# A fifth pair of weight buffers in a one-core routed feed-forward kernel, with tables and row loads issued earlier

## The chip, the cores and the metric

One core of a Trainium2 chip runs the whole kernel. The metric is device time in microseconds (us) of one launch; lower is better.

## The reference

For 8 sequences of 100 tokens with 512 features (800 tokens in all):

```python
# stage 1: each sequence b against its own context c[b] (722 x 512)
n  = layernorm(x)                                  # 8 x 100 x 512
x1 = n @ c.T                                       # 8 x 100 x 722
x  = x + (gelu_tanh(x1) * x1) @ c
# stage 2: 16 experts, each token goes to the one with the largest logit
h  = layernorm(x).reshape(800, 512)
logits = h @ router_w                              # 800 x 16
e  = argmax(logits); w = sigmoid(logits[e])
y  = gelu(h @ w1[e] + b1[e]) @ w2[e] + b2[e]       # w1: 512 x 1024, w2: 1024 x 512 per expert
out = x + w * y
```

All is fp32. The weights of one expert are 4 MB, those of all sixteen 64 MB; the context, which is read in two layouts, is some 24 MB.

## The kernel before

**Stage 1** walks over the 8 sequences. Two halves of one tile, `area`, hold the context of sequences b and b+1 in both layouts (even b in the first half). TensorE multiplies, transposes and computes the logits of sequence b-1 beside sequence b. For each sequence GpSimd scatters the finished rows (512 features, gate, mean, inverse root, output row number; `ROW` = 528 numbers) by indirect DMA into `rows` in DRAM, sorted by expert with a fixed capacity for each. When the last sequence is counted, each expert's list is padded with blank rows by four indirect DMAs (`s_pad`).

**Stage 2** works in units of 32 rows of one expert. A unit is a `first_layer` on TensorE (32 products of 256 columns, L409), a bias (L730) and Gelu on the other engines, a `second_layer` (64 products of 128 columns, L420), and `finish` on VectorE (L748, with the table copy L745), after which GpSimd scatters the rows to the output (L916). Three units are in flight: TensorE's order is first layer of j, transpose of the tokens of j+1 (L428, which waits for VectorE's `next_tokens`, L714), second layer of j-1. Gelu of unit j waits for the second layer of unit j-1.

This run has 32 units (1024 products at L409, 32 each). Units 0 to 3 are the head: the first rows of experts 0 to 3, known since sequence 5. The rest follows expert by expert from tables that VectorE works out (`units_of`, `plan`, `unit_tables`). From the reference's inputs the order is: units 4 and 5 for expert 0, 6 for expert 1, 7 for expert 2, 8 to 11 for expert 3, 12 for expert 4, 13 for 5, 14 for 6, then 2, 1, 3, 1, 2, 2, 2, 3 and 1 units for experts 7 to 15. TensorE's loop runs four rounds with four slots each; a slot's code is a unit with new weights and then an inner loop for further units of the same expert, which is jumped over where there is none.

**Weights.** `W1` and `W2` have four slots; expert e uses slot e % 4. SyncE loads a pair of matrices as four halves of 1 MB (L249). Sixteen halves come ahead of the loop, in the order W1, W1, W2, W2 of expert 0, then of 1, 2 and 3; `EARLY` says how many go out after which sequence of stage 1 (14 in all), the last two follow the first row loads. In the loop, the W1 of a slot is loaded again once the last first layer of its expert is done (`s_hp`), W2 one second layer later (`s_y`).

**Rows.** Unit 4 takes rows that SyncE loads with `load_first` (L284). Units whose number within an expert is higher take rows from `load_extra` (L230), which GpSimd issues on its own queue after the pads have landed and the tables are there (`s_eof`). Unit 5, the second unit of expert 0 in the loop, is the first such unit.

**SyncE's order after stage 1** is:

```python
sp.wait_ge(s_att, NB)                  # stage 1's last product
... rows and s_pad[0] landed
load_first(0, SLOTS, U, s_first[0])    # 4 DMAs, L284
load_weights(4 * SLOTS - sum(EARLY))   # 2 halves
sp.wait_ge(s_pad[1], 16)
load_first(SLOTS, 2 * SLOTS, 0, s_first[1])
... b2 of experts 4 to 15, 4 DMAs (L300); pads 2 and 3
load_first(2 * SLOTS, E, 0, s_first[2])
... the loop
```

## Time and profile before

| | |
|---|---|
| median of 3 runs | 294.36 us (292.44 to 294.53) |
| the profiled execution: its time | 294.75 us |
| the profiled execution: span from first to last instruction | 292.8 us |
| TensorE busy | 242.3 us (83% of the span) |
| VectorE, GpSimd, ScalarE busy | 120.6, 74.1, 32.4 us |
| moved by DMA | 100.93 MB, mean 345 GB/s |
| mean granted TensorE clock | 0.951 of full speed |

A busy TensorE is one that has products in flight, at whatever clock it is granted. GB/s tells more than the DMA share: many small packets fill the share and move little. SPq is SyncE's sequencer, which issues DMAs.

### The profile page before, as it was taken

The numbers are of one execution on the slowest core, as the hardware profiler recorded it, in microseconds if no ns is written. First come the engines' busy times: TensorE is split into PE (matmuls) and PEld (weight loads), VectorE is DVE, ScalarE is ACT, GpSimd is POOL, SyncE is SP. The second block draws the span as 40 slices with busy tenths as digits, with TensorE's granted clock in tenths as the row PEclk, the third lists the DMA queues.
The fourth block names the chain that finished last, engine by engine and source line by source line (L and its number), as shares of the span: only waits on it lengthen the run. The fifth ranks groups of instructions, "written<-read, shape, count | busy, mean of one in ns | idle before, by whom it ended". The sixth has DMA issues, their size and how long they took to land.

```text
span 292.8 us, 9809 instructions
## 1 busy us (share of the span) xinstructions
PE 242.3 (83%) x3767; PEld 172.5 (59%) x3768; DVE 120.6 (41%) x425; ACT 32.4 (11%) x76; POOL 74.1 (25%) x99
## 2 busy tenths in 40 slices
PE   0899999999999999973976399789799697797950
PEld 0769587686776845651753267567576464465640
DVE  3034344453443447631351135545355353363430
ACT  0410111110111102010010001011011000010100
POOL 2402032031222513633243102221212211212220
PEclk9999999999999997799695979999999999999996
DMA  6999899999999999769999999879999999999910
GB/s 239 382 381 355 287 318 384 374 338 380 355 407 384 355 361 422 286 204 250 180 315 293 405 413 388 309 294 423 424 422 421 423 422 420 424 424 421 420 78 8
DMA packets 22149, 100.93 MB, mean 345 GB/s; under 512 B 4099, under 2 KB 7815, under 8 KB 12913
## 3 DMA queue, kind: packets, MB, share of 16 engines
q1 hardware_dynamic: 18336, 94.35, 85.9%
q0 software_dynamic: 3648, 6.03, 6.5%
q8 instruction: 14, 0.23, 0.3%
q10 hardware_dynamic: 144, 0.27, 0.3%
q14 instruction: 7, 0.05, 0.1%
HBM read 95.93 MB, written 5.14 MB: 345 GB/s over the span
## 4 chain that ended last, share of the span: by engine, by line
PE 64%; DMA 17%; issue 8%; SPq 3%; DVE 3%; POOL 2%; DVEq 1%; POOLq 0%
PE bank L340 15%; PE bank L347 14%; PE bank L420 14%; PE bank L409 14%; DMA W<-in_w 9%; DMA area<-rows 3%; SPq L249 2%; DMA out<-area,out_at 2%; DMA rows<-area,pad_at 2%; PE bank L428 2%; PE bank L355 2%; PE bank L325 1%; PE bank L331 1%; DMA xs<-in_x 1%; POOL rows L908 1%
## 5 line engine op out<-in xcount | busy, mean ns | idle before, releaser
L409 PE MATMUL bank<-W,area 128*32 128x256 f32 x1024 | 68.2, 406 | 25.3 <-issue 18.0
L420 PE MATMUL bank<-W,area 128*32 128x128 f32 x2048 | 66.1, 284 | 1.2 <-DVE area L748 1.2
L409 PEld LDWEIGHTS bank<-W,area 128*32 128x32 f32 x1024 | 34.3, 115 | 48.6 <-issue 28.1
L420 PEld LDWEIGHTS bank<-W,area 128*32 128x32 f32 x2048 | 57.0, 114 | 6.3 <-DVE area L748 1.4
L916 POOL DMA_INDIRECT out<-area,out_at x32 | 31.3, 979 | 112.6 <-DVE area L748 108.1
L340 PEld LDWEIGHTS bank<-xnT,area 128*128 128x128 f32 (+1 forms) x384 | 45.0, 195 | 4.7 <-issue 4.6
L347 PE MATMUL bank<-area,hidT 128*100 128x512 f32 (+1 forms) x96 | 46.8, 601 | 0.0
L340 PE MATMUL bank<-xnT,area 128*128 128x100 f32 (+1 forms) x384 | 45.5, 281 | 1.3 <-issue 1.3
L724 DVE STREAM_TRANSPOSE area<-bank 128x256 f32<-128x256 f32 x32 | 14.4, 450 | 59.3 <-PE bank L409 56.2
L516 ACT ACTIVATE area<-area 128x256 f32<-128x256 f32 x32 | 13.3, 416 | 152.2 <-PE bank L420 144.5
L866 POOL DMA_INDIRECT rows<-row,pos x8 | 8.6, 1070 | 49.1 <-DVE pos L594 41.4
L347 PEld LDWEIGHTS bank<-area,hidT 128*100 128x100 f32 (+1 forms) x96 | 13.7, 167 | 10.0 <-issue 10.0
L428 PEld LDWEIGHTS bank<-con,area 128*128 128x128 f32 x33 | 4.8, 144 | 19.8 <-issue 19.7
L428 PE MATMUL bank<-con,area 128*128 128x128 f32 x33 | 11.4, 344 | 5.1 <-DVE area L714 5.1
L550 DVE TENSOR_TENSOR hidT<-hidT,bank 128x300 f32<-128x300 f32 x16 | 7.4, 464 | 19.5 <-ACT hidT L488 19.5
L714 DVE TENSOR_SCALAR area<-area 128x128 f32 (+1 forms) x28 | 9.7, 347 | 12.0 <-DMA area<-rows 9.9
L730 DVE TENSOR_TENSOR area<-area,b1s 128x256 f32<-128x256 f32 x32 | 13.6, 424 | 1.1 <-DVE area L724 0.2
L748 DVE SCALAR_TENSOR_TENSOR area<-bank,area 128x128 f32 (+1 forms) x28 | 9.8, 351 | 8.3 <-issue 6.2
L488 ACT ACTIVATE hidT<-bank 128x300 f32<-128x300 f32 x16 | 6.7, 421 | 56.8 <-PE bank L340 56.8
L230 POOL DMA_DIRECT2D area<-rows x12 | 8.4, 703 | 11.5 <-issue 11.5
L854 POOL TENSOR_TENSOR row<-ve_t,con 100x4 f32<-100x4 f32 x8 | 8.4, 1052 | 9.6 <-DVE ve_t L536 9.6
L325 PE MATMUL bank<-con,xs 100*128 100x100 f32 x32 | 4.5, 265 | 7.1 <-DVE xs L544 7.1
(110 smaller groups left out, 149.3 us busy)
## 6 DMA issues: line engine op xcount, KB each, us to landing
W<-in_w SPq DMA_DIRECT2D x64, 1024.0 KB, 15.4
area<-in_ctx_main SPq DMA_DIRECT2D x8, 1280.0 KB
area<-in_ctxT_a SPq DMA_DIRECT2D x8, 768.0 KB, 9.5
area<-in_ctxT_b SPq DMA_DIRECT2D x8, 676.0 KB, 8.7
xs<-in_x SPq DMA_DIRECT2D x8, 200.0 KB
area<-in_ctx_rest SPq DMA_DIRECT2D x8, 160.0 KB
area<-rows POOLq DMA_DIRECT2D x12, 66.0 KB, 8.1
xs<-in_b SPq DMA_DIRECT2D x4, 192.0 KB, 10.9
```

Source lines behind the costliest of these rows:

```text
L340: last = nc.tensor.matmul((p_xa, p_xb)[part][0:n, T * c:T * c + T], ctxTs[b % 2][part][:, k, P * c:P * c + n], xnT[:, k, :], start=(k == 0 ...
L347: last = nc.tensor.matmul(p_att[0:T, :], hidT[0:CW[c], c, :], cxs[b % 2][0:CW[c], c, :], start=(c == 0), stop=(c == SC - 1))
L409: last = nc.tensor.matmul(p_h[U * q:U * q + U, 0:FQ], curT[:, U * k:U * k + U], mine, start=(k == 0), stop=(k == KD - 1), tile_position=(0 ...
L420: last = nc.tensor.matmul(p_y[U * q:U * q + U, 0:DQ], hT[:, U * c:U * c + U], W2[:, slot, c, DQ * q:DQ * q + DQ], start=(c == 0), stop=(c ...
L428: nc.tensor.transpose(p_blk[:, 0:P], cur, ident).then_inc(s_blk, 1)
L516: nc.scalar.activation(hT, h_pre, ACT.Gelu).then_inc(s_act, 1)
L714: nc.vector.tensor_scalar(cur, mine[:, 0:DQ], mine[:, DQ + 1:DQ + 2], mine[:, DQ + 2:DQ + 3], ALU.subtract, ALU.mult).then_inc(s_next, 1)
L724: nc.vector.transpose(h_pre, p_h[:, 0:FQ]).then_inc(s_hT, 1)
L730: nc.vector.tensor_tensor(view, view, bias.unsqueeze(3).to_broadcast([P, 2, Q, U]), ALU.add).then_inc(s_hb, 1)
L748: nc.vector.scalar_tensor_tensor(out=y_out[:, at, :].rearrange("p o d -> p (o d)"), in0=p_y[:, 0:DQ], scalar=mine[:, DQ:DQ + 1], in1=mine[ ...
L866: nc.gpsimd.indirect_dma_start(rows, bass.IndirectOffsetOnAxis(ap=pos[b % RB][:, :], axis=0), row[:, b % RB, :], None, bounds_check=last_r ...
L916: nc.gpsimd.indirect_dma_start(out_q, bass.IndirectOffsetOnAxis(ap=out_at[:, r:r + 1], axis=0), y_out[:, r, :], None, bounds_check=last_ou ...
```

## The change

A fifth pair of buffers is added for expert 0 alone: `W1x` is a tile of its own, `W2x` lies in the first half of `area`, which is free once sequence 6 is through. Experts 1 to 15 then use the four slots in turn, expert e slot (e-1) % 4. The second weights of the last slot move into `late`, a tile that also holds small tiles of stage 1 (`rw`, `xnT`, `hidT`, `tT`, `row`), so they can be loaded only when these are done with.

Twenty halves come ahead of SyncE's loop: W1 of experts 0, 1, 2, 3, then W2 of 1 and 2, W2 of 0, W2 of 3, W1 of 4, W2 of 4. Twelve go out during stage 1 (`EARLY`), two after sequence 6, two after the first row loads, two after the loads of `b2`, two once `late` is free.

On TensorE the matrices of the tables (L449 to L451) move ahead of unit 2's first layer; on VectorE `plan` moves ahead of unit 1 and `unit_tables` to just behind the finish of unit 0. SyncE issues the first two `load_extra`, behind two weight halves, and then both remaining `load_first`; GpSimd issues the other `load_extra` before the first output scatters. TensorE's loop now starts at expert 1, with expert 0's units 4 and 5 and the step to expert 1 written out ahead of it; in each round it steps through slots 1, 2, 3 and 0.

```diff
 
 
-EARLY = (0, 0, 1, 1, 1, 2, 4, 5)
+EARLY = (0, 0, 1, 1, 1, 2, 4, 3)
 
 C_ID, C_NH = 0, P
...
 
         W1 = sb("W1", [P, SLOTS, KD, F])
-        W2 = sb("W2", [P, SLOTS, KF, D])
+        W2 = sb("W2", [P, SLOTS - 1, KF, D])
+        W1x = sb("W1x", [P, KD, F])
...
 
-        rw, rwc = sb("rw", [P, KD, E]), sb("rwc", [P, KD, E])
+        late = [sb(f"late{i}", [P, KF // 2 * D]) for i in range(2)]
+        taken = [0, 0]
+        def work(shape, i):
+            n = math.prod(shape[1:])
+            taken[i] += n
...
-        tT = sb("tT", [P, KD, T])
-        row = sb("row", [T, RB, ROW])
+        xnT, hidT, tT = work([P, KD, T], 0), work([P, SC, T], 0), work([P, KD, T], 0)
+        row = work([T, RB, ROW], 1)
         bn_x, ag_x, ve_x, rs_x = sb("bn_x", [T, 6]), sb("ag_x", [T, 2]), sb("ve_x", [T, 1]), sb("rs_x", [T, 1])
...
-        prefix = part(E * E)[0:MAXU, :].rearrange("p (e n) -> p e n", e=E)
-        assert used <= 2 * (SC * D + KD * S)
+        used = [0, 0]
+        def part(n, i):
+            used[i] += n
+            assert used[i] <= SC * D + KD * S
+            return halves[i][:, used[i] - n:used[i]]
+        W2x = part(KF * D, 0).rearrange("p (k d) -> p k d", k=KF)
+        cur, curT = part(DQ, 0), part(KD * U, 0)
+        h_pre, hT = part(KF * U, 0), part(KF * U, 0)
...
-        b2q = sb("b2q", [Q, SLOTS, DQ])
+        b2q = work([Q, SLOTS, DQ], 0)
+        def second_half(slot, h):
+            n = KF // 2
+            if slot is None:
+                return W2x[:, n * h:n * h + n, :]
+            if slot == SLOTS - 1:
+                return late[h][:, :].rearrange("p (k d) -> p k d", k=n)
+            return W2[:, slot, n * h:n * h + n, :]
+        def first_half(slot, h):
+            n = KD // 2
+            return (W1x[:, n * h:n * h + n, :] if slot is None else W1[:, slot, n * h:n * h + n, :])
         ident, neg_half = con[:, C_ID:C_ID + P], con[0:T, C_NH:C_NH + 1]
         ones_f = con[:, C_ONE:C_ONE + P]
...
+            def both(half, slot, w, signals):
+                return [(half, slot, w, signals, 0), (half, slot, w, signals, 1)]
+            def first_weights(i):
+                return both(first_half, i, w1[i + 1], s_w1[i])
+            def second_weights(i):
+                return both(second_half, i, w2[i + 1], s_w2[i])
+            early_weights = iter(both(first_half, None, w1[0], s_w1x) + first_weights(0) + first_weights(1) + first_weights(2)
+                                 + second_weights(0) + second_weights(1) + both(second_half, None, w2[0], s_w2x)
+                                 + second_weights(2) + first_weights(3) + second_weights(3))
 
             def load_weights(n):
...
 
+            sp.wait_ge(s_att, NB - 1)
+            load_weights(2)
             sp.wait_ge(s_att, NB)
             for i in range(RB):
                 sp.wait_ge(s_row[i], 16 * len(range(i, NB, RB)))
             sp.wait_ge(s_pad[0], 16)
             load_first(0, SLOTS, U, s_first[0])
-            load_weights(4 * SLOTS - sum(EARLY))
-            sp.wait_ge(s_pad[1], 16)
+            load_weights(2)
+            for i in range(1, PADS):
+                sp.wait_ge(s_pad[i], 16)
+            sp.wait_ge(s_eof, 2)
+            for k in range(2):
+                load_extra(sp, k, s_extra[k])
             load_first(SLOTS, 2 * SLOTS, 0, s_first[1])
+            load_first(2 * SLOTS, E, 0, s_first[2])
...
                              ).then_inc(s_b2_rest, 16)
-            for i in range(2, PADS):
-                sp.wait_ge(s_pad[i], 16)
-            load_first(2 * SLOTS, E, 0, s_first[2])
+            load_weights(2)
+            sp.wait_ge(s_x1ps[1], NB)
+            sp.wait_ge(s_rwc, 1)
+            sp.wait_ge(s_tps, NB)
+            sp.wait_ge(s_lgps, NB)
+            sp.wait_ge(s_tops, NB)
+            sp.wait_ge(s_b2ps, 1)
+            load_weights(2)
+            def next_weights(s, before, first, second):
+                sp.wait_ge(s_hp, before)
+                load_half(first_half, s, first, s_w1[s], 0)
+                load_half(first_half, s, first, s_w1[s], 1)
+                sp.wait_ge(s_y, before + 1)
+                load_half(second_half, s, second, s_w2[s], 0)
+                load_half(second_half, s, second, s_w2[s], 1)
 
             sp.wait_ge(s_plan, 1)
-            with sp.Fori(1, E // SLOTS) as g:
+            rounds = (E - 1) // SLOTS
+            with sp.Fori(1, rounds) as g:
                 for s in range(SLOTS):
-                    before = sp.value_load(ends[0:1, bass.ds(SLOTS * g + (s - SLOTS), 1)],
-                                           min_val=SLOTS + s + 1, max_val=MAXU)
-                    one = bass.ds(SLOTS * g + s, 1)
-                    first, second = (w[one].rearrange("o p k f -> (o p) k f") for w in (w1, w2))
-                    sp.wait_ge(s_hp, before)
-                    load_half(W1[:, s], first, s_w1[s], 0)
-                    load_half(W1[:, s], first, s_w1[s], 1)
-                    sp.wait_ge(s_y, before + 1)
-                    load_half(W2[:, s], second, s_w2[s], 0)
-                    load_half(W2[:, s], second, s_w2[s], 1)
+                    before = sp.value_load(ends[0:1, bass.ds(SLOTS * g + (s + 1 - SLOTS), 1)],
+                                           min_val=SLOTS + s + 2, max_val=MAXU)
+                    one = bass.ds(SLOTS * g + (s + 1), 1)
+                    next_weights(s, before, *(w[one].rearrange("o p k f -> (o p) k f") for w in (w1, w2)))
+            for s in range(E - 1 - SLOTS * rounds):
+                e = SLOTS * rounds + s + 1
+                before = sp.value_load(ends[0:1, e - SLOTS:e - SLOTS + 1], min_val=SLOTS + s + 2, max_val=MAXU)
+                next_weights(s, before, w1[e], w2[e])
         @block.tensor
         def _(pe):
...
             transpose_tokens(0)
             transpose_x2(NB - 1)
-            first_layer(0, 0, 16)
+            first_layer(0, None, 16)
             transpose_tokens(1)
...
             transpose_tokens(2)
-            second_layer(0, 0, 16)
-            first_layer(2, 2, 16)
+            second_layer(0, None, 16)
             pe.wait_ge(s_tab, 16)
             pe.wait_ge(s_pos, NB)
             nc.tensor.matmul(p_rk[0:1, 0:MAXU], unit_f[:, 0:1], ident[0:MAXU, 0:MAXU], start=True, stop=False)
             nc.tensor.matmul(p_rk[0:1, 0:MAXU], unit_f[:, 1:2], packing, start=False, stop=True)
             nc.tensor.matmul(p_rk[0:1, 64:64 + EXTRA], unit_f[:, 2:3], picked[:, :], start=True, stop=True
                              ).then_inc(s_eofps, 1)
+            first_layer(2, 1, 16)
             transpose_tokens(3)
-            second_layer(1, 1, 16)
-            first_layer(3, 3, 16)
-            second_layer(2, 2, 16)
+            second_layer(1, 0, 16)
+            first_layer(3, 2, 16)
+            second_layer(2, 1, 16)
             transpose_tokens(4)
+            def end_of(e, least):
+                at = slice(e, e + 1) if isinstance(e, int) else bass.ds(e, 1)
+                return pe.value_load(ends[0:1, at], min_val=SLOTS + least + 1, max_val=MAXU)
+            def further(first, end, slot, loaded):
+                with pe.If(end > first + 1):
+                    with pe.Fori(first + 1, end) as j:
+                        first_layer(j, slot, None)
+                        transpose_tokens(j + 1)
+                        second_layer(j - 1, slot, loaded)
+            def change(first, slot, loaded, prior, was):
+                first_layer(first, slot, loaded)
+                transpose_tokens(first + 1)
+                second_layer(first - 1, prior, was)
             pe.wait_ge(s_plan, 1)
+            change(SLOTS, None, 16, SLOTS - 2, 16)
+            end = end_of(0, 0)
+            further(SLOTS, end, None, 16)
+            change(end, 0, 16, None, 16)
             with pe.Fori(0, E // SLOTS) as g:
                 loaded = pe.snap(16 * g + 16)
-                prior = pe.snap(16 * g + (g + 3) % 4 // 3 * 16)
-                first = pe.value_load(starts[0:1, bass.ds(SLOTS * g, 1)], min_val=SLOTS, max_val=MAXU - 1)
-                for s in range(SLOTS):
-                    at = bass.ds(SLOTS * g + s, 1)
-                    end = pe.value_load(ends[0:1, at], min_val=SLOTS + s + 1, max_val=MAXU)
-                    first_layer(first, s, loaded)
-                    transpose_tokens(first + 1)
-                    second_layer(first - 1, (s - 1) % SLOTS, loaded if s > 0 else prior)
-                    with pe.If(end > first + 1):
-                        with pe.Fori(first + 1, end) as j:
-                            first_layer(j, s, None)
-                            transpose_tokens(j + 1)
-                            second_layer(j - 1, s, loaded)
+                first = end_of(SLOTS * g, 0)
+                for s in range(SLOTS - 2):
+                    end = end_of(SLOTS * g + (s + 1), s + 1)
+                    further(first, end, s, loaded)
+                    change(end, s + 1, loaded, s, loaded)
                     first = end
-            second_layer(units(pe) - 1, SLOTS - 1, 16 * (E // SLOTS))
+                end = end_of(SLOTS * g + (SLOTS - 1), SLOTS - 1)
+                further(first, end, SLOTS - 2, loaded)
+                with pe.If(g < E // SLOTS - 1):
+                    first, end = end, end_of(SLOTS * g + SLOTS, SLOTS)
+                    change(first, SLOTS - 1, loaded, SLOTS - 2, loaded)
+                    further(first, end, SLOTS - 1, loaded)
+                    change(end, 0, pe.snap(loaded + 16), SLOTS - 1, loaded)
+            second_layer(units(pe) - 1, SLOTS - 2, 16 * (E // SLOTS))
 
         @block.scalar
         def _(act):
...
             pads()
             units_of()
+            plan()
             hidden_units(1)
             tokens(2)
             hidden_bias(1, slice(1, 2))
@@ -775,11 +856,10 @@
             dve.wait_ge(s_b2v, 1)
             residual_bias(slice(0, 1), head_of(0))
             finish(0, head_of(0))
+            unit_tables()
             dve.wait_ge(s_pre[3], 16)
             next_tokens(3, head_of(3))
-            plan()
             hidden_units(2)
-            unit_tables()
             tokens(3)
             hidden_bias(2, slice(2, 3))
             residual_bias(slice(1, 2), head_of(1))
...
             dve.wait_ge(s_first[1], 16 * Q)
             unit(SLOTS + 1, e5, before5, mine5, after5)
+            with dve.Fori(SLOTS + 2, 2 * SLOTS) as j:
+                unit(j, *unit_of(j))
             dve.wait_ge(s_b2_rest, 16 * Q)
-            with dve.Fori(SLOTS + 2, SLOTS + AHEAD - 1) as j:
-                unit(j, *unit_of(j))
             more_loads = dve.value_load(counts[0:1, 1:2], min_val=1, max_val=EXTRA - AHEAD)
             dve.wait_ge(s_first[2], 16 * Q)
             dve.wait_ge(s_more, 16 * more_loads)
...
                 apart()
             pool.wait_ge(s_eof, 2)
-            for k in range(2):
-                load_extra(pool, k, s_extra[k])
-            scatter_unit(1, 1, s_head_done)
             for k in range(2, AHEAD):
                 load_extra(pool, k, s_ahead)
-            scatter_unit(2, 2, s_head_done)
-            scatter_unit(3, 3, s_head_done)
+            scatter_unit(0, 0, s_head_done)
+            scatter_unit(1, 1, s_head_done)
             more_loads = pool.value_load(counts[0:1, 1:2], min_val=1, max_val=EXTRA - AHEAD)
             with pool.Fori(AHEAD, more_loads + AHEAD) as k:
                 load_extra(pool, k, s_more)
             pairs = pool.snap((pool.value_load(counts[0:1, 0:1], min_val=E, max_val=E + EXTRA) + 1) // 2)
+            for j in range(2, SLOTS):
+                scatter_unit(j, j, s_head_done)
             for r in range(2):
                 scatter_unit(SLOTS + r, SLOTS + r, s_done[r])
             with pool.Fori(1, pairs) as i:
```

`load_extra`, `transpose_tokens`, `unit` and the stage-1 code are unchanged. `change` and `further` are shown whole.

## Rows read from the trace of the kernel before

**Rows 1.** The page: granted clock and bytes in 40 slices of 7.32 us.
```profile
PEclk9999999999999997799695979999999999999996
...
GB/s 239 382 381 355 287 318 384 374 338 380 355 407 384 355 361 422 286 204 250 180 315 293 405 413 388 309 294 423 424 422 421 423 422 420 424 424 421 420 78 8
```

**Rows 2.** Stretches: busy us of each engine, granted clock, DMA share, GB/s.
```profile
121.00:124.90 3.90, 3.90 (x105) 2.75 (x97) 2.12 (x13) 0.42 (x1) 1.94 (x2) 1.00 0.53 198
...
138.00:145.00 7.00, 6.04 (x89) 4.57 (x93) 2.90 (x11) 0.42 (x1) 1.59 (x2) 0.52 1.20 179
...
183.40:193.50 10.10, 8.11 (x195) 5.75 (x194) 4.51 (x15) 0.83 (x2) 2.56 (x3) 1.00 0.73 258
193.50:280.30 86.80, 74.37 (x1811) 52.72 (x1810) 41.45 (x128) 7.50 (x18) 17.80 (x19) 1.00 1.00 418
```

**Rows 3.** TensorE's waits, 106 to 205 us: in total, times, longest.
```profile
PE bank L409 <- issue: 13.7, 9, 4.1
PE bank L428 <- DVE area L714: 5.1, 1, 5.1
```

**Rows 4.** TensorE's waits, 205 to 293 us.
```profile
PE bank L409 <- DMA W<-in_w: 7.3, 7, 1.7
```

**Rows 5.** The chain that ended last, 118 to 200 us: start, us, what.
```profile
121.01 5.74 DMA rows<-area,pad_at
...
128.45 9.12 DMA area<-rows
...
138.16 0.12 DVE area L714
...
139.40 3.64 PE bank L420 x64
143.04 2.64 PE bank L409 x32
...
152.29 4.08 issue
156.37 3.64 PE bank L409 x32
...
164.35 4.04 issue
...
185.36 1.55 issue
```

**Rows 6.** The same chain, 228 to 293 us.
```profile
238.26 26.81 DMA W<-in_w
```

**Rows 7.** TensorE in order of time, 117 to 132 us, idle before in brackets.
```profile
119.09 2.80 PE L420 MATMUL bank<-W,area 128*32 128x128 f32 x64
121.72 1.90 PE L409 MATMUL bank<-W,area 128*32 128x256 f32 x32
...
127.60 1.93 PE L420 MATMUL bank<-W,area 128*32 128x128 f32 x64
...
131.65 0.64 PE L409 MATMUL bank<-W,area 128*32 128x256 f32 x8 [1.86 <-issue]
```

**Rows 8.** Weight halves issued by SyncE from 85 to 94 us, and landing.
```profile
L249 SPq DMA_DIRECT2D W<-in_w x9: 432/486/2937, 85.2 to 92.2; - x9
...
DMA to landing us min/median/max: 13.9/22.9/32.6
```

**Rows 9.** The same from 127 to 129 us: the last two halves before the loop.
```profile
L249 SPq DMA_DIRECT2D W<-in_w x2: 418/424/430, 127.3 to 127.8; - x2
...
DMA to landing us min/median/max: 5.5/8.0/10.4
```

**Rows 10.** SyncE's issues in order of time.
```profile
131.13 6.85 SPq L300 DMA_DIRECT2D xs<-in_b  x4
138.09 4.96 SPq L284 DMA_DIRECT2D area<-rows  x4
```

**Rows 11.** SyncE's issues in order of time, 145.8 to 155 us.
```profile
145.91 8.28 SPq L249 DMA_DIRECT2D W<-in_w  x4
```

More of the change, by code:

```diff
@@ L1 @@
 from contextlib import ExitStack
+import math
 import numpy as np
@@ L115, in build @@
         W1 = sb("W1", [P, SLOTS, KD, F])
-        W2 = sb("W2", [P, SLOTS, KF, D])
+        W2 = sb("W2", [P, SLOTS - 1, KF, D])
+        W1x = sb("W1x", [P, KD, F])
         con = sb("con", [P, C_ALL])
-        rw, rwc = sb("rw", [P, KD, E]), sb("rwc", [P, KD, E])
+        late = [sb(f"late{i}", [P, KF // 2 * D]) for i in range(2)]
[3 more added lines that the diff above has]
+            taken[i] += n
+            assert taken[i] <= KF // 2 * D
+            flat = late[i][0:shape[0], taken[i] - n:taken[i]]
+            return flat.rearrange("p (a b) -> p a b", a=shape[1])
+        rw, rwc = work([P, KD, E], 0), work([P, KD, E], 0)
         b1s = sb("b1s", [P, E, KF])
@@ L142, in build @@
         done, spare, n_f = sb("done", [MAXU, E]), sb("spare", [MAXU, E]), sb("n_f", [MAXU, E])
-        n_i, ends, starts = sb("n_i", [MAXU, E], I32), sb("ends", [1, E], I32), sb("starts", [1, E], I32)
+        n_i, ends = sb("n_i", [MAXU, E], I32), sb("ends", [1, E + 1], I32)
         left, room = sb("left", [MAXU, E]), sb("room", [MAXU, E])
@@ L245, in load_ctxT, with load_half @@
                 sp.dma_start(ctxTs[b % 2][part], (ctxT_a, ctxT_b)[part][b]).then_inc(s_ctxT[b % 2][part], 16)
-            def load_half(dst, src, signals, h):
-                n = dst.shape[1] // 2
-                sp.dma_start(dst[:, n * h:n * h + n], src[:, n * h:n * h + n]).then_inc(signals[h], 16)
-            early_weights = iter([(W[:, e], w[e], signal[e], h) for e in range(SLOTS)
-                                  for W, w, signal in ((W1, w1, s_w1), (W2, w2, s_w2)) for h in range(2)])
+            def load_half(half, slot, src, signals, h):
+                dst = half(slot, h)
+                n = dst.shape[1]
+                sp.dma_start(dst, src[:, n * h:n * h + n]).then_inc(signals[h], 16)
+            def both(half, slot, w, signals):
[7 more added lines that the diff above has]
+                                 + second_weights(2) + first_weights(3) + second_weights(3))
             def load_weights(n):
@@ L402, in first_layer @@
             def first_layer(j, slot, loaded):
+                W, signals = (W1x, s_w1x) if slot is None else (W1[:, slot], s_w1[slot])
                 pe.wait_ge(s_cur, j + 1)
@@ L405, in first_layer @@
                     if loaded is not None and k % 2 == 0:
[L406 removed]
+                        pe.wait_ge(signals[k // 2], loaded)
                     for q in range(Q):
[L408 removed]
+                        mine = W[:, k, :].rearrange("p (c q i) -> p c q i", c=KF, q=Q)[:, :, q, :]
                         last = nc.tensor.matmul(p_h[U * q:U * q + U, 0:FQ], curT[:, U * k:U * k + U], mine,
@@ L413, in second_layer @@
             def second_layer(j, slot, loaded):
+                signals = s_w2x if slot is None else s_w2[slot]
                 pe.wait_ge(s_yo, j + 2)
@@ L673, in plan @@
             def plan():
-                nc.vector.tensor_scalar(ends[:, :], end_f[0:1, :], float(SLOTS), None, ALU.add)
-                nc.vector.scalar_tensor_tensor(out=starts[:, :], in0=end_f[0:1, :], scalar=float(SLOTS), in1=n_i[0:1, :],
-                                               op0=ALU.add, op1=ALU.subtract)
+                nc.vector.tensor_scalar(ends[:, 0:E], end_f[0:1, :], float(SLOTS), None, ALU.add)
                 nc.vector.tensor_copy(counts[:, 0:1], end_f[0:1, E - 1:E])
@@ L825, in _ @@
             last = others + (SLOTS - 2)
-            with dve.Fori(SLOTS + AHEAD - 1, last) as j:
+            with dve.Fori(2 * SLOTS, last) as j:
                 unit(j, *unit_of(j))
```

29 lines of the change are left out of this document (10 added, 19 removed).

## The prediction

> **What bounds the kernel now.** I read the 40 slices of the page first [rows 1]. From about 200 us the core moves 420 GB/s without a gap until 280 us, and it does so nowhere else for long: between 117 and 161 us the slices fall to 180 to 315 GB/s, and the clock digits fall to 5 to 7 in five slices between 110 and 176 us. So there are two regimes. The late one is shown by two stretches [rows 2]: 258 GB/s from 183.4 to 193.5 us, then 418 GB/s for 86.8 us. In it the weights of experts 7 to 15 come in, and TensorE waits 7.3 us in total for them [rows 4]; the chain runs 26.81 us through weight loads alone [rows 6]. What sets the start of that regime is not the transfer but the release of expert 3's slot: its four units (8 to 11) must be through before expert 7's weights can be asked for. Everything from there on has the same length, some 97 us and a tail. So the end moves by as much as the end of unit 11 moves, and I look for what holds up units 0 to 11.
>
> The waits of TensorE between 106 and 205 us [rows 3] are 13.7 us of "issue" ahead of first layers (no semaphore that the profile sees) and 5.1 us for VectorE's tokens. The chain [rows 5] puts them in order: the pads' DMA of 5.74 us, then GpSimd's load of unit 5's rows, 9.12 us until 137.57, then the tokens at 138.16, the second layer of unit 3 at 139.40, the first layer of unit 5 until 145.68. Then two stalls of 4.08 and 4.04 us, ahead of unit 7 and inside unit 8. These lie where TensorE's code jumps over the "further units" of experts 1 and 2 for the first time; a later round shows only 1.55 us at its start. After such an idle time the clock is low: 64 products took 3.64 us at a granted clock of 0.52 [rows 2, 5] against 1.93 at full clock [rows 7], and a first layer 3.64 against 1.90.
>
> **The fifth pair.** Its point is to have expert 4 loaded ahead. Before, expert 4's four halves go out at 145.91 and until 154.19 [rows 11]. After, they stand on SyncE behind two extra-row loads, eight `load_first` and four `b2` loads. From 128.2 us I count 4.96 us for four `load_first` issues, up to as much for the other four (they are half the size), 6.85 us for `b2` [rows 10], and up to 2 us for the extras, an estimate: 141 to 147 us, and I take 145. So the transfers leave about when they left before, only undivided. Experts 5, 6 and 7 are released by the same units as before. I cost this part at nothing. The cover is that expert 4 is needed only by unit 12, after 180 us.
>
> **Expert 0's second weights come last.** Before, they were halves 3 and 4. Now they are halves 13 and 14. As many halves are issued by about 95 us as before (14), and before the last of these went out at 92.2 and landed 32.6 us later, at 124.8 [rows 8]. Its transfer is the same. So the second layer of unit 0, which ran from 119.09 [rows 7], can do its second half only from 124.8: it ends at 125.8 at full clock (half of 1.93) or 126.7 at the low clock (half of 3.64). I take 126.7, since TensorE is nearly idle for 6 us and the clock digit of that slice is 7, of the one before too [rows 1]. VectorE stands in `finish` of unit 0 meanwhile, and behind it on its queue are the tables, the tokens of unit 3 and all of unit 2; SyncE waits for the tables with all its row loads queued behind.
>
> From the end of that layer to the end of unit 2's second layer before is 121.9 to 129.5, 7.6 us at full clock. The low stretch costs more: after the 5.1 us wait two layers took 3.64 + 2.64 instead of 3.8, 2.4 us lost [rows 5], of which 0.9 is already in the 126.7. So the transpose for unit 4 comes at 126.7 + 7.6 + 1.5 = 135.8 us, against 129.5 before. The bounds are 133.4 (no low clock) and 141.1 (all of it at low clock, 7.6 x 1.9).
>
> **Row loads moved to SyncE.** The extra rows of unit 5 go out at some 128.3 us, as before (128.45), since pads and tables are both there. They stand behind two weight halves; the like pair before went out at 127.3 and 127.8 and landed 5.5 and 10.4 us later, at 132.8 and 138.2, beside `b2` packets that now come behind them [rows 9, 10]. I put the rows at 134 (bounds 133 and 139). The Trainium skill (DMA: Bandwidth & Descriptors, "Queues, rings and completion order") says that a queue's descriptors are taken in ring order and that an engine takes turns between queues, which speaks against moving small loads from GpSimd's queue behind 2 MB on SyncE's. No row here shows a small load in that place; by the 10.4 us it would be 139, by the bare transfer 133.
>
> They are wanted when VectorE reaches the tokens of unit 5: 0.7 us after the transpose of unit 4 (copy and bias) and the read of two table entries, between nothing and the 1.86 us of the idle time ahead of unit 4 [rows 7], so at 137 to 138. So this load is hidden. From there the chain before took 1.83 us to the second layer of unit 3 (137.57 to 139.40). So that layer starts 3.6 us after the transpose (2.5 to 4.4), and with 1.93 + 1.90 at full clock unit 5's first layer ends at 135.8 + 3.6 + 3.8 = 143.2, against 145.68. **Gain: 2.5 us.** The remaining loads (ahead rows on GpSimd, `load_first`) are issued earlier than before and were not waited for then; they cost nothing.
>
> **Units 6 to 11.** The same work with the same two first-round jumps. The loop's entry, with its register reads, moves from unit 4 to unit 7 (at most the 1.86 us given back, and hidden behind a jump's 4 us). The start of a round ahead of unit 12 (1.55 us) becomes a branch. I take zero for these together, with 1.5 us on either side.
>
> **Unit 13.** The jump over "further units" of expert 4 is now in round 0, so run for the first time: one more stall of 4.08 and then a first layer at low clock, 1.7 more: 5.8 us. It delays the second layer of unit 12, which releases W2 of expert 8. Ahead of that in the queue are four halves, 4.19 MB or 10 us at 418 GB/s, and the layer would come some 4.5 us after that of unit 11 (two layers of 1.9 and what lies between), so with the 5.8 at 10.3: the transfer runs dry by 0 to 3 us. I take 1.
>
> **Sum.** -2.5 + 1 = -1.5 us on the profiled 294.75, 293.25; that execution lies 0.39 above the median of the runs, so 292.9 us is forecast, 290.5 to 296 with the bounds of the small terms.
>
> **The rivals.** (a) The clock: TensorE is granted full clock from 124.8 on and the transfer doesn't run dry. The transpose then comes at 133.4, unit 5 ends at 140.8, the gain is 4.9: 289.5. For it: the half layer at 121 us counts as work; against it: each idle time of 4 to 5 us before was followed by a low clock [rows 2, 5].
> (b) One of the two stalls in units 7 and 8 goes, since the new code lies otherwise against whatever is fetched: another 5.8 us, 287.1. The Trainium skill (Runtime: NRT & Kernel Launch, "Instruction fetch mechanics") says that code comes in blocks of 256 instructions, and that a jump out of what is loaded waits for a fetch; where the blocks' borders fall in the new code nothing here tells. By that rule a third stall is as likely as one fewer.
> (c) Slower: the late second weights of expert 0 leave the clock low through units 1 to 3. The transpose for unit 4 comes at 141.1, unit 5 ends 2.8 us later than before, and with unit 13's 1 us the time is 298.2. It decides from a transpose at 138.2 us; below that the rows' gain wins.
> (d) The fifth pair does more than I say: weights in flight earlier. It can't move the end of unit 11, which waited for no weight [rows 3], so it gives the forecast again.
>
> **How the numbers follow.** The forecast has 0.55, (a) 0.13, (b) 0.15, (c) 0.17. A measurement of this kernel can tell about 1% from no change, 2.9 us: faster is below 291.4, slower above 297.3. Faster: (a), (b) and 0.04 of the forecast, 0.32; slower: (c), 0.17; same 0.51. The range takes in (b), and (c) nearly to its end: 287 to 298.
>
> **What would show it.** The second layer of unit 0 waits for a weight DMA until about 125 us; TensorE's wait for VectorE's tokens (5.1 us) is gone or under 2; unit 5's first layer ends near 143; stalls near 4 us at units 7, 8 and 13; expert 4's halves leave SyncE near 145; from unit 11's end on, the same 97 us at some 420 GB/s. It is wrong if unit 0's second weights land near 119, if stalls of 4 us come in another number, or if the 420 GB/s begins at another distance from unit 11.

## Result and profile after

| | before | after |
|---|---|---|
| median | 293.15 us (290.72 to 295.82, 10 runs) | 296.02 us (294.12 to 298.89, 10 runs) |
| ratio | | 1.0108, 95% interval 1.0063 to 1.0154 |
| profiled execution | 294.75 us, span 292.8 | 298.73 us, span 297.1 |

The change makes the kernel 1% slower; the forecast was 292.9 us, 0.5% below the 294.36 known then. Single runs of one kernel spread by 1% either way. The profiled execution of after lies 2.7 us above its median, that of before 1.6 above its own, so of its 4.3 us more of span some 1.4 are chance. The ratios compare runs within 1.5% of a kernel's fastest, where after's profiled execution just isn't (1.57%); where the mean over all runs says something else, I give it.

"Product" below is what the trace counts. One matmul call of the program makes two of them, and two weight loads: a first layer is 16 calls and 32 products, a second layer 32 calls and 64 products.

The page after, clock and bytes (to rows 1), and the transfers of kind "instruction", which is code; before has 14 of these:

```profile
PEclk9999999999999999599977779979999999999995
...
GB/s 231 374 379 358 296 320 400 348 367 382 349 421 373 320 399 414 229 324 191 152 340 414 374 350 239 302 330 424 423 420 423 420 423 421 423 423 418 370 24 7
...
q8 instruction: 17, 0.28, 0.4%
```

The chain that ended last, after, 96 to 205 us and the late part (start, length, what; to be read beside rows 5 and 6 of before):

```profile
96.28 26.85 DMA area<-in_w
...
123.17 1.94 PE bank L481 x32
...
137.40 1.96 PE bank L481 x64
...
139.74 0.83 PE bank L469 x9
...
140.75 1.50 PE bank L469 x23
...
146.72 4.60 issue
151.32 3.20 PE bank L481 x62
154.52 3.47 issue
157.99 3.28 PE bank L469 x32
...
164.12 0.79 issue
...
165.96 3.51 issue
...
183.64 1.73 PE bank L469 x32
...
188.07 1.93 PE bank L469 x32
...
192.15 3.08 issue
195.23 3.43 PE bank L469 x32
...
242.13 26.70 DMA W<-in_w
```

The head went as forecast. Unit 0's second layer waits for its second half until 123.12 (a DMA of 26.85 us is on the chain where the pads were), the wait of 5.1 us for the tokens is down to 0.4, unit 3's second layer starts at 137.40 and unit 5's first layer ends at 142.25, against 145.68. Then the 3.4 us are given back. One stall is new: 4.60 us inside the second layer of unit 5, where the code runs straight on, and the 62 products behind it take 3.20 us at a granted clock of 0.59, where 64 took 1.88 us just before. The stalls at units 7 and 8 are hardly changed: 3.47 us, then 0.79 and 3.51, where before had 4.08, 0.54 and 4.04. Unit 11's first layer ends at 185.37, against 183.22. The waits from 106 to 205 us (beside rows 3) agree:

```profile
PE bank L469 <- issue: 14.4, 10, 3.5
PE bank L481 <- issue: 5.1, 3, 4.6
PE bank L481 <- DMA area<-in_w: 4.9, 2, 3.8
...
PE bank L489 <- DVE area L794: 0.4, 1, 0.4
```

Stretches of after (beside rows 2): until expert 3 is through, nothing is asked for, fifth pair or not; after it comes unit 13's stall.

```profile
182.00:186.00 4.00, 4.00 (x110) 2.95 (x105) 2.10 (x8) 0.42 (x1) 0.61 (x2) 1.00 0.14 50
...
192.20:200.80 8.60, 5.57 (x97) 3.25 (x97) 2.25 (x7) 0.42 (x1) 0.97 (x1) 0.80 0.92 321
204.00:284.00 80.00, 70.90 (x1722) 49.72 (x1714) 39.20 (x121) 7.08 (x17) 16.49 (x17) 1.00 0.98 409
```

With that stall (3.08 us, then a first layer of 3.43 instead of 1.93) the release of expert 4's second weights comes late, and the DMA moves 321 GB/s for 8.6 us. From unit 11's end to the last long wait for weights it is now 268.83 - 185.37 = 83.5 us, before 265.07 - 183.22 = 81.9. In sum: -3.4 (head) + 5.6 (units 6 to 11) + 1.6 (unit 13) = 3.8 of the 4.3 us.

That the stalls of 3 us and more are waits for code can be read from the trace: a window of the view of DMA shows when a transfer of kind "instruction" ran. This is the line of after from 148.6 to 148.9 us, inside the new stall:

```profile
q8 instruction: 1, 0.02, 25.2%
```

Narrowed down in this way, transfers of code in after lie at 148.7, 155.2, 167.1 and 192.5 us. The stalls end at 151.32, 157.99, 169.47 and 195.23, each 2.4 to 2.8 us later. From 200 to 286 us there is no such transfer.

### The profile page after: what moved, and what is told of

It is laid out like the page before. It is cut to its first block, busy times and chain, and to the rows that moved or that the text cites. A ratio compares the mean times of both kernels' runs of the same rounds, so it can differ in the third digit from the quotient of the medians.

```text
span 297.1 us, 9782 instructions
## 1 busy us (share of the span) xinstructions
PE 242.7 (82%) x3767; PEld 171.6 (58%) x3768; DVE 120.8 (41%) x424; ACT 32.4 (11%) x76; POOL 72.6 (24%) x97
## 4 chain that ended last, share of the span: by engine, by line
PE 63%; DMA 21%; issue 10%; DVE 2%; SPq 1%; DVEq 1%; POOL 1%; POOLq 0%
PE bank L481 16%; PE bank L469 15%; PE bank L399 13%; PE bank L406 12%; DMA area<-in_w 9%; DMA W<-in_w 9%; DMA out<-area,out_at 2%; PE bank L489 2%; PE bank L414 1%; PE bank L384 1%; DMA xs<-in_x 1%; SPq L276 1%; PE bank L390 1%; DVE area L828 0%; PE bank L422 0%
## 5 line engine op out<-in xcount | busy, mean ns | idle before, releaser
L469 PEld LDWEIGHTS bank<-W,area 128*32 128x32 f32 x928 | 30.7, 115 | 44.5 <-issue 27.4
L481 PE MATMUL bank<-W,area 128*32 128x128 f32 x1600 | 50.3, 277 | 2.2 <-DVE area L828 1.6
L399 PEld LDWEIGHTS bank<-late,area 128*128 128x128 f32 (+1 forms) x384 | 44.5, 193 | 4.7 <-issue 4.6
L406 PE MATMUL bank<-area,late 128*100 128x512 f32 (+1 forms) x96 | 46.8, 601 | 0.0
L481 PEld LDWEIGHTS bank<-W,area 128*32 128x32 f32 x1600 | 43.2, 111 | 6.1 <-DVE area L828 2.1
L399 PE MATMUL bank<-late,area 128*128 128x100 f32 (+1 forms) x384 | 45.0, 279 | 1.3 <-issue 1.3
L598 ACT ACTIVATE area<-area 128x256 f32<-128x256 f32 x32 | 13.3, 416 | 156.4 <-PE bank L481 152.0
L946 POOL DMA_INDIRECT rows<-late,pos x8 | 8.6, 1073 | 49.3 <-DVE pos L676 37.6
L406 PEld LDWEIGHTS bank<-area,late 128*100 128x100 f32 (+1 forms) x96 | 13.7, 167 | 10.0 <-issue 10.0
L481 PE MATMUL bank<-area 128*32 128x128 f32 x192 | 9.4, 360 | 9.5 <-DMA area<-in_w 4.9
L481 PEld LDWEIGHTS bank<-area 128*32 128x32 f32 x192 | 7.6, 146 | 10.7 <-issue 8.8
L564 ACT COPY late<-bank 128x400 f32<-128x400 f32 x16 | 7.9, 492 | 25.3 <-PE bank L384 21.3
```

Of the source, the lines that this page charges most:

```text
L399: last = nc.tensor.matmul((p_xa, p_xb)[part][0:n, T * c:T * c + T], ctxTs[b % 2][part][:, k, P * c:P * c + n], xnT[:, k, :], start=(k == 0 ...
L406: last = nc.tensor.matmul(p_att[0:T, :], hidT[0:CW[c], c, :], cxs[b % 2][0:CW[c], c, :], start=(c == 0), stop=(c == SC - 1))
L469: last = nc.tensor.matmul(p_h[U * q:U * q + U, 0:FQ], curT[:, U * k:U * k + U], mine, start=(k == 0), stop=(k == KD - 1), tile_position=(0 ...
L481: last = nc.tensor.matmul(p_y[U * q:U * q + U, 0:DQ], hT[:, U * c:U * c + U], second_half(slot, c // (KF // 2))[:, c % (KF // 2), DQ * q:D ...
L598: nc.scalar.activation(hT, h_pre, ACT.Gelu).then_inc(s_act, 1)
L946: nc.gpsimd.indirect_dma_start(rows, bass.IndirectOffsetOnAxis(ap=pos[b % RB][:, :], axis=0), row[:, b % RB, :], None, bounds_check=last_r ...
```

## Experiments

All are timed against runs of before on the same chip. The intervals of 95% stand in brackets. Theories A and B are those of the expectation printed above each result. The diffs are condensed to the lines that matter.

**One half of the change each.** `rows_only` is before with the moved tables, `load_extra` on SyncE and the earlier `load_first`; `pair_only` is after without these.

```diff
 # rows_only: before.py
-            load_weights(4 * SLOTS - sum(EARLY)); s_pad[1]; load_first(SLOTS, 2 * SLOTS, ...)
+            load_weights(2); s_pad[1:]; s_eof
+            load_extra(sp, 0..1); load_first(SLOTS, 2 * SLOTS, ...); load_first(2 * SLOTS, E, ...)
```

> The kernel before with only the tables and row loads of the changed one; no fifth pair, TensorE's loop as before. Theory A (the changed kernel lost by TensorE's first-run stalls, four of 3.1 to 4.6 us against two before): this one has the loop of before and no late weights, unit 5's first layer ends near 139 instead of 145.7, the stalls stay two, and it is 4 to 7 us faster than before, ratio 0.976 to 0.986. Theory B (moved row loads bring little, because something else is late next): within 1 us of before, ratio 0.997 to 1.003.

Measured: 0.9918 (0.9880 to 0.9956); mean over all 12 runs 292.38 against 293.75, 0.995. The rows' half of the change is a gain, of theory A's sign and at most half its size: unit 5's first layer ends at 144.44, not 139. TensorE's waits in rows_only, 118 to 145 us, and a piece of its chain:

```profile
PE bank L430 <- DVE area L716: 6.9, 3, 5.6
...
127.29 9.79 DMA area<-rows
```

TensorE still waits 5.6 us for unit 5's tokens: the row load, 9.79 us until 137.07, is the next thing late.

> The changed kernel with tables and row loads as in the kernel before; only the fifth pair, the new order of weights and TensorE's new loop stay. Theory A (first-run stalls): three or four stalls of 3 to 4.6 us stay after unit 5, unit 5 ends at 146 or later, and it is 5 to 8 us slower than before, ratio 1.017 to 1.027. Theory B (the moves are worth nothing, the pair costs 3 us alone): ratio 1.008 to 1.013, the same as the changed kernel.

Measured: 1.0154 (1.0090 to 1.0218). The fifth pair with the new loop costs 1.5% alone, between B's 1.013 and A's 1.017: it is this half that loses.

**What the fifth pair's half consists of.** `loop_before` has the four slots, transfers and row loads of before and only TensorE's loop in the changed form; its branches lie at the same instruction numbers as in after (counted from the program, four instructions to a matmul call). `loop_rows` is the same on `rows_only`.

```diff
+            change(SLOTS, 0, 16, SLOTS - 1, 16)
+            end = end_of(0, 0)
+            further(SLOTS, end, 0, 16)
+            change(end, 1, 16, 0, 16)
             with pe.Fori(0, E // SLOTS) as g:
-                ... slots 0, 1, 2, 3
+                ... slots 1, 2, 3, and if g < 3: slot 0 and the step to 1
```

> The kernel before (four slots, its transfers and row loads) with TensorE's loop in the changed form: units 4 and 5 and the step to expert 1 ahead of the loop, then slots 1, 2, 3, 0 in each round. TensorE's branches lie at the same instruction numbers as in the changed kernel. Theory A (the loop's form and place carry the loss): stalls inside unit 5's second layer, at units 7, 8 and 13 as in the changed kernel; ratio to before 1.010 to 1.018, like pair_only's 1.016. Theory B (late weights or the transfers' order carry it): ratio 0.997 to 1.004.

Measured: 1.0073 (1.0028 to 1.0118). The chain of loop_before (start, length, what):

```profile
141.24 1.88 PE bank L409 x32
...
149.13 4.69 issue
153.83 3.64 PE bank L409 x32
...
160.79 0.79 issue
...
162.64 4.60 issue
...
181.37 1.73 PE bank L409 x32
...
189.84 3.12 issue
192.97 3.42 PE bank L409 x32
```

The ratio lies between theory B's 1.004 and A's 1.010, and of A's four stalls three came. Unit 5 ends at 143.12, unit 11 at 183.10; from there to the end of unit 13's first layer it is 13.3 us, against 10.1 before. Unit 13's stall is here without any fifth pair, and the stall inside unit 5's second layer isn't, though the code lies in the same place by count.

> rows_only (moved tables and row loads) with the same loop form: all of the change but the fifth pair of buffers. Theory A: about the changed kernel's time, 1.005 to 1.012, so the pair itself is worth nothing either way. Theory B: about rows_only's, 0.992 to 0.997.

Measured: 1.0064 (1.0021 to 1.0107). Against rows_only's 0.9918 the loop form costs 1.5% (1.0% by the means over all runs, 1.0048 and 0.995); it turns the rows' gain into a loss. So beside the moved rows the loop's form carries most of the loss, and the pair itself adds 0.4% (1.0108 against 1.0064), which the intervals don't tell from nothing. In the setting of before it carries half: 0.7% of pair_only's 1.5%.

`late_w2` has before's loop and only the order of the early halves changed:

```diff
-    W1, W2 of expert 0, then of 1, 2, 3
+    W1 of experts 0, 1, 2, 3, then W2 of 1, 2, 0, 3
```

> The kernel before with only the order of its sixteen early halves changed: W1 of experts 0 to 3, W2 of 1, 2, 0, 3, so that expert 0's second weights are halves 13 and 14 as in the changed kernel. TensorE waits at unit 0's second layer until about 123 to 125 us. If the head's delay carries through (it did in my prediction until unit 5's rows, which land at 137.6, cover it): the end of unit 5 stays at 145.7 to 147, ratio 0.998 to 1.006. If late weights are the loss: 1.008 or more.

Measured: 1.0069 (1.0036 to 1.0103). TensorE waits for the second weights as it should (waits of late_w2, 112 to 145 us):

```profile
PE bank L421 <- DMA W<-in_w: 3.8, 2, 2.1
```

The time is beyond my 1.006 and short of the 1.008 that would have called late weights the loss; the mean over all 12 runs is 1.010. But the profiled run, the fastest of its kernel (293.07), shows no loss: TensorE goes on at 120.75 and unit 5 ends at 144.43, against 145.68 before. So late weights cost something in most runs, about the other half of pair_only's 1.5%, and the profile at hand doesn't show where.

`swap` is after with expert 0's second weights in slot 2's tile and expert 3's in `area`, so that expert 0's can be halves 9 and 10 instead of 13 and 14.

```diff
-            if slot is None: return W2x[...]
+            if slot == 2: return W2x[...]
+            if slot is None: return W2[:, 2, ...]
+            early halves: W2 of expert 0 ahead of W2 of 1 and 2
```

> The changed kernel, but expert 0's second weights lie in the tile of slot 2 and expert 3's in the first half of area, so that expert 0's go out two places earlier than experts 1 and 2's and nothing late is wanted by unit 0. Theory A (late second weights cost the head, stalls cost the rest): TensorE doesn't wait at unit 0's second layer, unit 5's first layer ends at 139 to 140 instead of 142.25, the stalls stay; 2 to 3 us faster than the changed kernel, ratio to before 0.999 to 1.004. Theory B (what is gained in the head is given back at the stalls): ratio 1.008 to 1.012 as the changed kernel.

Measured: 1.0005 (0.9960 to 1.0050), but the mean over all 12 runs is 296.14 against 293.75, 1.008. The ratio is in theory A's range and the mean in B's, so this run doesn't settle what the late weights cost in after. The wait at unit 0 is gone, and in its place TensorE waits 4.9 us for unit 5's tokens, so unit 5 ends at 143.28, 1 us later than in after. Theory A's 139 to 140 was wrong: behind the late weights stood the row load.

**Where the code lies.** N semaphore increments at the start of TensorE's program move all its later code by N instructions.

```diff
+            for _ in range(N):
+                pe.sem_inc(s_apart_t, 1)
             pe.wait_ge(s_con0, 16)
```

> The changed kernel with 64 semaphore increments put at the start of TensorE's program, where it is idle until 7 us; all its later code lies 64 instructions further on. Theory A (where the borders of fetched code fall decides how many first-run stalls there are): the stalls after unit 5 change in number or place, and the time by 3 to 6 us either way. Theory B (a stall belongs to each jump, wherever the borders are, or comes from the transfers in flight): four stalls of the same size at the same units, time within 1 us of the changed kernel, ratio to before 1.007 to 1.014.

> The changed kernel with 128 semaphore increments at the start of TensorE's program. With 64 of them the loop's code was fetched again in its third round (ten more fetches from 230 us on, stalls of 8.5 and 3.5 us), and the stall inside unit 5's second layer was gone. Theory A (the place of the loop against the borders of 256 instructions decides): fetches repeat in later rounds at some shifts and not at others; here either they do, ratio to before above 1.05, or they don't, with three or four first-run stalls at other instructions than in the changed kernel, ratio 0.99 to 1.02. Theory B (64 more increments cost that time by themselves, whatever the borders): twice the cost, ratio above 1.10.

> The same with 192 increments. Theory A: again one of the two outcomes, no trend with the number of increments; if the loop's code is not fetched again, the ratio is 0.99 to 1.02, set by the first-run stalls left between units 5 and 13. Theory B: ratio above 1.15.

Measured on after: 1.0745 (1.0673 to 1.0817), 1.2257 (1.2196 to 1.2318) and 1.0894 (1.0833 to 1.0955). Of the three expectations only shift128's held in its ratio, since none counted the time of the increments themselves. They hold up the first product, from 7.11 to 10.89, 20.66 and 30.43 us: 9.8 us for 64 beyond what TensorE had to spare. Without this delay the spans are 314.7, 343.8 and 293.2 us (after's is 297.1), so there is no trend with N and theory B of the last two falls. The transfers of code on shift128's page:

```profile
q8 instruction: 41, 0.67, 0.8%
```

TensorE's stalls in shift128 between 205 and 357 us, in the view of waits (total, how often, the longest):

```profile
PE bank L471 <- issue: 47.5, 12, 13.8
```

By count the loop's 1650 instructions touch 7 blocks of 256 in after and shift192 and 8 in shift64 and shift128; there are 17, 18, 26 and 41 transfers of code, in this order. In the two with 8 blocks the transfers go on in later rounds, with stalls of up to 8.5 and 13.8 us; in the two with 7 the loop's code comes once. The Trainium skill (Runtime: NRT & Kernel Launch, "Instruction fetch mechanics") gives TensorE room for 2048 instructions, refilled in blocks of 256, the next one fetched while the current one runs. That fits these four runs, if a loop of 8 blocks and one fetched ahead is one too many; this step is mine. The same section says that a taken branch whose target lies outside the current window of two blocks waits for a fetch. That doesn't hold for the loops of 7 blocks: they would be fetched again in every round, and after has no transfer of code from 200 to 286 us. After's loop keeps within 7 blocks by 0.08 of a block, by my count.

> The kernel before with 64 increments at the start of TensorE's program. Theory A: its loop has the same eight units of code as the changed kernel's but a shorter way into it; its two stalls (units 7 and 8) move or one of them goes or comes, ratio 0.98 to 1.03, and above 1.05 only if fetches repeat in later rounds. Theory B (the changed kernel alone is sensitive, by its longer program): within 0.5% of before, stalls as before.

Measured: 1.0133 (1.0088 to 1.0178); the first product comes 3.8 us late, which is 1.3%, and the span without it is 292.9, as before. There are 15 transfers of code and none in later rounds, and two stalls as before, of 4.65 and 5.56 us. By count this loop begins 0.08 of a block behind a border in before and 0.33 here, 7 blocks either way, so this run doesn't test 8.

Whether a better place would rescue the change: the same shift in a branch that is never taken, on after and on swap.

```diff
+            with pe.If(never > 0):
+                for _ in range(N): pe.sem_inc(s_apart_t, 1)
```

> The changed kernel with the same 192 increments at TensorE's start, now inside a branch that is never taken: all later code lies as in shift192, but nothing is executed for it. Counting four instructions to a product, the loop's code of some 1650 instructions begins 0.48 of a block of 256 behind a border in the changed kernel (7 blocks), 0.73 with 64 more (8), 0.98 with 128 (8), 0.23 with 192 (7). Theory A (only the borders count): 7 blocks, no fetch in later rounds, first products at 7.1 us, and first-run stalls as in shift192 (3.9 in unit 5's second layer, 5.8 ahead of unit 7, 1.0 and 1.8 in units 8 and 13): ratio to before 0.995 to 1.005. Theory B (shift192 was quick after its start because stage 1 was late against something else): ratio 1.008 or more.

Measured: 1.0102 (1.0061 to 1.0144), as after; 1.008 by the means. The 7 blocks and the 18 transfers are as A had them, its ratio wasn't: stalls move (1.44 and 2.29 us inside layers, 5.81 at unit 7, 1.73 inside unit 13's first) and unit 11 ends at 183.1, but the time doesn't fall.

> swap (1.0005) with the same branch and 192 increments. If the late second weights and the place of the code are separate costs, their gains add: ratio 0.985 to 0.995, faster than both kernels. If the head's gain is eaten by the stall ahead of unit 7: 0.997 to 1.003.

> swap with 160 increments in the branch: the loop begins 0.11 of a block behind a border, about where that of the kernel before lies (0.08). 7 blocks: no fetch in later rounds. Theory A: stalls inside first layers move by 32 instructions, within 1% of swap192, 0.985 to 1.0.

> swap with 224 increments in the branch: the loop begins 0.36 of a block behind a border. 7 blocks again: no fetch in later rounds, 0.985 to 1.0. If this one is fetched again (over 20 fetches, ratio above 1.05), the count of blocks is not what decides.

Measured: 1.0189, 1.0186 and 1.0147 (each some 0.006 either way), with 18, 17 and 18 transfers of code. The counts of blocks held, the gains did not add; every one of these is slower than swap, by the means too (1.016, 1.014 and 1.013 against 1.008). In swap192 TensorE waits 7.8 us for unit 5's tokens, which is no stall of code. Moved within seven blocks, after changed by nothing and swap by 1.4 to 1.8% (0.5 to 0.8% by the means), in no direction that I can foretell.

**The row load.** `rows_first` is rows_only with the two `load_extra` ahead of the two weight halves.

> The variant of before with moved tables and row loads (0.992), but SyncE's two extra-row loads go ahead of the two weight halves instead of behind. In that variant TensorE still waits 5.65 us for unit 5's tokens. Theory A (the rows wait in SyncE's queue behind 2 MB of weights): they land 3 to 5 us earlier, that wait falls to 1 to 3 us, unit 5's first layer ends at 141 to 142 instead of 144.4, ratio to before 0.978 to 0.988. Theory B (the time from issue to landing is the load's own): the wait stays over 4.5 us, ratio 0.988 to 0.996.

Measured: 1.0021 (0.9984 to 1.0059), outside both theories and 1% slower than rows_only; by the means 1.003 against 0.995. The rows are there much earlier: VectorE's tokens of unit 5, which began at 137.67 in rows_only, begin at 131.55 (timeline of rows_first; line, engine, the wait before in brackets).

```profile
131.55 0.34 DVE L716 TENSOR_SCALAR area<-area 128x128 f32 x1 [2.27 <-DMA area<-rows]
```

So a small load behind 2 MB of weights in one queue does wait for them, as the prediction feared. But TensorE's second layer of unit 3 now waits 2.1 and 3.1 us for expert 3's second weights, which went behind, and unit 5 ends at 144.80. Units 6 to 11 then take 38.5 us instead of 36.8, 1.4 of it by a stall of 1.85 us inside unit 6's first layer, where rows_only had 0.41 with the same TensorE program. `rows_early` takes the weights out of the queue by issuing them in stage 1:

```diff
-EARLY = (0, 0, 1, 1, 1, 2, 4, 5)
+EARLY = (0, 0, 1, 1, 1, 2, 4, 7)
...
             load_first(0, SLOTS, U, s_first[0])
-            load_weights(2)
```

> rows_only with all sixteen early halves issued in stage 1 (EARLY ends in 7), so that nothing but row loads is on SyncE's queue after it. The DMA moved 198 and 72 GB/s between 121 and 127 us before. Theory A: that time takes the two halves, unit 5's rows land 3 to 5 us earlier, unit 5 ends at 140 to 142; ratio 0.980 to 0.990. Theory B (the pads' DMA is slowed as much by the two more halves in flight as the rows gain): 0.990 to 1.0.

Measured: 0.9932 (0.9891 to 0.9972), 291.37 us median; mean over all runs 0.994. The ratio is in theory B's range, unit 5's end (141.52) in A's. It is faster than before and after, and not to be told from rows_only. TensorE's waits in rows_early, 118 to 145 us:

```profile
PE bank L410 <- issue: 2.4, 2, 2.0
PE bank L429 <- DVE area L715: 1.9, 1, 1.9
```

and its stretch from 121 to 127 us:

```profile
121.00:127.00 6.00, 6.00 (x151) 4.19 (x147) 2.78 (x11) 0.83 (x2) 0.82 (x1) 1.00 1.00 405
```

The DMA now moves 405 GB/s from 121 to 127 us, where it moved 147 in rows_only. The wait for unit 5's tokens is gone; the 1.9 us are for unit 4's. The pads' DMA takes 8.16 us (5.72 in rows_only), and the extra rows leave at 132.05 instead of 127.29: theory B's brake. Unit 11 ends at 179.56, 1.6 us before rows_only's, and the ratio shows nothing of it.

## Why the prediction was wrong

The step that failed is the cost of the fifth pair's half of the change. The prediction put it at 1 us (unit 13) and took nothing for TensorE's new loop in units 6 to 11. By the ratios this half costs 1.5%, 4.5 us, and the rows' half gains 0.8%, 2.4 us; for the head with both halves 2.5 was forecast. The difference of the two, 2.1 us, is most of the 2.9 between the medians. By its parts:

- **Release of expert 3's slot sets the late regime, and the fifth pair moves nothing there:** right. After unit 11 the length is the same up to unit 13's 1.6 us, and the DMA falls to 50 GB/s ahead of it with the pair there. Expert 4's halves left SyncE at 139.81 and 141.91 instead of the forecast 145, and nothing waited for them.
- **Head:** right in size. Forecast 143.2 for unit 5's first layer, 142.25 measured; the weights landed 1.7 us earlier than taken, the low clock was there.
- **Row loads on SyncE:** hidden in after, as said, but only because the head was late too. In rows_only and swap they landed at 137.07 and 135.25, inside the bounds of 133 and 139, and are what TensorE waits for.
- **Units 6 to 11: this step failed.** I took zero, with 1.5 us either side, on the ground of "the same two first-round jumps". It was 43.1 us instead of 37.5 in the profiled run, and 40.0 in loop_before. The two jumps cost no more than before in after, and the reads of the loop's entry stayed hidden as forecast: the stall ahead of unit 7 was 3.47 us against 4.08. What I had left out is that a straight piece of code can wait for its code too: 4.60 us, and 1.4 more by the low clock behind it. In loop_before, without that stall, the same two jumps took 4.69, 0.79 and 4.60 us.
- **How typical that is:** after's profiled execution lies 2.7 us above the median, and its 43.1 us are more than in any other profile here. With before's loop it was 36.8 to 38.5 us, and 40.5 in before64; with the new one 38.3 in swap, 39.0 in loop_rows, 39.6 in pair_only and up to 41.5 in swap192. So the sign rests on the ratios, and the 5.6 us on one execution.
- **Unit 13:** right, 1 forecast, 1.6 found, though the stall was 3.08 us and not 4.08. It is in loop_before too, without any fifth pair.
- **Signs:** of rival (b) I used one side. A third stall was named "as likely as one fewer", and got no price and no share in the slower cases. Priced as the others at 5.8 us it gives 298.7; the measured 296.0 lies between this and the forecast 292.9.
- **Rival (c)** gave the right side with the wrong mechanism: the clock was granted at 0.51 from 120.0 to 126.8 us and in full from there to 140, not low through units 1 to 3, and the delay didn't reach unit 5. Yet late_w2 is 0.7% slower, by a way that stays open.

Open stays also what decides the stall inside unit 5's second layer: after has it (4.6 us), swap 3.0, pair_only 1.0, loop_before and loop_rows none, all with code in the same place by count. The trace shows the nearer cause. In the first three the ninth transfer of code lies at 148.7, 148.1 and 147.3 us, and the stall ends 2.5 to 2.6 us later; TensorE had got there at 146.72, 147.74 and 148.80. In loop_before and loop_rows the ninth lies at 143.9 and 144.9, before TensorE came. Why it runs late in some is not shown; the traffic of that moment may decide, and no run tests it.

## What to carry to other kernels

Before adding buffers, ask which release the transfers wait for: here the fifth pair let expert 4's weights leave 6 to 11 us earlier, nothing waited for them, and the code and the order of loads that it needed cost 1.5%. Count a loop's instructions against the blocks in which the engine's code is fetched whenever its code is moved or grown, and price the first run of new code, jump or not: the trace shows when each transfer of code ran. When a wait is taken away, look for the transfer that queues right behind it. Of this change the tables and row loads alone were worth keeping, with the weights ahead of them in the queue or issued in stage 1, but not behind them.

## What the runs showed of the hardware

64 semaphore increments on TensorE take 9.8 us, 0.153 us each (shift64, shift128, shift192). A loop of some 1650 instructions was fetched again in its rounds at the two places where it touches 8 blocks of 256 by count (26 and 41 transfers of code), with single stalls up to 13.8 us; shift128's span is 51 us longer than before's without the increments' own delay. At the places where it touches 7 it came once (17 and 18 transfers in after and shift192). The stalls of 3 us and more in after's first round end 2.4 to 2.8 us after a transfer of code, also where no jump is taken.
